# Three layout changes of an attention block: VectorE block transposes, or DMA through DRAM rows

### What is the reference?

```python
q = jnp.einsum('btc,hdc->bhtd', x, Wq)            # H = 16 heads, DH = 64
k = jnp.einsum('btc,hdc->bhtd', x, Wk)
gate_v = jnp.einsum('btc,hec->bthe', x, Ws)       # E = 8 experts
w, sel = jax.lax.top_k(gate_v, K)                 # K = 2
wsig = jax.nn.sigmoid(w)
oh = jax.nn.one_hot(sel, E, dtype=x.dtype)
mix_v = jnp.einsum('bthk,bthke->bthe', wsig, oh)
proj_v = jnp.einsum('btc,edc->bted', x, Wv)       # projected values
v = jnp.einsum('bthe,bted->bhtd', mix_v, proj_v)  # mixed values
scores = jnp.einsum('bhid,bhjd->bhij', q * scale, k)
probs = jax.nn.softmax(scores, axis=-1)
attn = jnp.einsum('bhij,bhjd->bihd', probs, v)    # attention results
gate_o = jnp.einsum('btc,hec->bthe', x, Wd)
_, sel_o = jax.lax.top_k(gate_o, K)
mask_o = jax.nn.one_hot(sel_o, E, dtype=x.dtype).sum(axis=3)
res = jnp.einsum('bthe,bthd,efd->bthf', mask_o, attn, Wo)
return res.sum(axis=2)
```

### What was edited?

The block transposes of psb, V2 and attn on VectorE are gone. Instead SyncE writes each tile to DRAM rows (`keep`, `put`, `store`; runs of 2 KB, 2 KB and 1 KB), and ScalarE's DMA queue reads them back in the new layout (`refetch`, `fetch`, `read`), each as four DMAs of 1,024 runs of 256 bytes. The reads are placed in the slots 12 (P2), 24 and 1 (v), 18.5 and 2.5 (A2b). The first `mix` moves from slot 13 to 13.5, `z` of the first sequence from 22.5 to 23.5 and its `out` from 27 to 28. Semaphores follow: s_p2 and s_A2 count 64 for each change of layout, s_v becomes two semaphores.

```diff
+        p_dram = nc.dram_tensor("proj_rows", [NP, P, NT * NE * DH], F32).ap()
+        v_dram = nc.dram_tensor("mixed_rows", [NP, 2, P, 32, DH], F32).ap()
+        a_dram = nc.dram_tensor("attn_rows", [NP, 2, P, 2, H * DH], F32).ap()
         gate_dram = nc.dram_tensor("gate_rows", [2, NSEQ, DM], F32).ap()
...
         plan(1.5, ("A2b", "attn", 1))
-        plan(3.5, ("A2b", "turn", 1))
+        plan(1.0, ("A2b", "store", 1, 3), scalar=2.5)
+        plan(2.5, ("A2b", "read", 1))
+        plan(1.0, ("A2a", "fetch", 1))
         plan(4.5, ("M2", "transpose"), scalar=5.0)
         plan(4.5, ("A2b", "spread", 1))
...
         plan(11.5, ("A0", "spread", 0))
+        for j in range(4):
+            plan(8.0 + j, ("A0", "keep", j))
+        plan(12.0, ("A0", "refetch"))
         for rc in range(4):
-            t = 13.0 + 2 * rc
+            t = 13.5 + 2 * rc
             plan(t, ("A0", "mix", rc, 0), scalar=t + 0.5)
             plan(t + 1, ("A0", "mix", rc, 1), scalar=t + 1.5)
+            for s in range(2):
+                plan(t + 1 + s, ("A0", "put", rc, s))
             if rc < 3:
                 plan(t + 1, ("A0", "spread", rc + 1))
+        plan(24.0, ("A0", "fetch", 0))
         plan(16.0, ("M0", "norm"))
         plan(17.0, ("M0", "scale"))
         plan(18.5, ("M0", "transpose"), scalar=19.0)
         plan(18.0, ("A2a", "attn", 0))
-        plan(18.5, ("A2a", "turn", 0))
+        for part in range(4):
+            plan(5.5 + 4 * part, ("A2a", "store", 0, part))
+        for part in range(3):
+            plan(21.5 + 4 * part, ("A2a", "store", 1, part))
+        plan(18.5, ("A2a", "read", 0))
         plan(20.5, ("A2a", "spread", 0))
         for j in range(4):
-            plan(22.5 + j, ("A2a", "z", 0, j), scalar=23.0 + j)
+            plan(23.5 + j, ("A2a", "z", 0, j), scalar=24.0 + j)
             plan(21.0 + j, ("M0", "project", j), vector=21.0 + j)
-        plan(27.0, ("A2a", "out", 0), vector=27.5)
+        plan(28.0, ("A2a", "out", 0), vector=28.5)
...
+                elif name == "keep":
+                    t = a[0]
+                    sp.wait_ge(s_ps.sem, s_ps.at(k, t + 1))
+                    sp.dma_start(p_dram[k, :, t * 512:(t + 1) * 512], psb[:, t * 512:(t + 1) * 512]).then_inc(s_pw.sem, 16)
+                elif name == "put":
+                    rc, s = a
+                    sp.wait_ge(s_v2.sem, s_v2.at(k, 2 * rc + s + 1))
+                    sp.dma_start(v_dram[k, s, :, 8 * rc:8 * rc + 8, :], V2[:, s, 8 * rc:8 * rc + 8, :]).then_inc(s_vw.sem, 16)
+                elif name == "store":
+                    s, part = a
+                    heads = slice(4 * part * DH, (4 * part + 4) * DH)
+                    sp.wait_ge(s_oa.sem, s_oa.at(k, 4 * s + part + 1))
+                    sp.dma_start(a_dram[k, s, :, :, heads], attn[:, :, :, :].rearrange("p b h d -> p b (h d)")[:, :, heads])\
+                        .then_inc(s_aw.sem, 16)
...
                 elif name == "mix":
                     rc, s = a
                     fill(b, s_v2, lag, 2 * rc + s + 1)
-                    pe.wait_ge(s_p2.sem, s_p2.at(k, 1))
+                    pe.wait_ge(s_p2.sem, s_p2.at(k, 64))
...
-                    pe.wait_ge(s_A2.sem, s_A2.at(k, s + 1))
+                    pe.wait_ge(s_A2.sem, s_A2.at(k, 64 * (s + 1)))
...
-                    pe.wait_ge(s_v.sem, s_v.at(k, s + 1))
+                    pe.wait_ge(s_v[s].sem, s_v[s].at(k, 64))
...
-                            act.wait_ge(s_v.sem, s_v.at(k - 1, 1))
-                        act.wait_ge(s_p2.sem, s_p2.at(k, 0))
+                            act.wait_ge(s_vw.sem, s_vw.at(k - 1, 128))
                     nc.scalar.activation(psb[:, t * 512:(t + 1) * 512], X[:, :], ACT.Copy).then_inc(s_ps.sem, 1)
                 elif name == "mix":
                     rc, s = a
                     act.wait_ge(s_vm.sem, s_vm.at(k, 2 * rc + s + 1))
-                    act.wait_ge(s_p2.sem, s_p2.at(k, 1))
-                    if (rc, s) == (0, 1):
-                        if is_pair(k - 1):
-                            act.wait_ge(s_v.sem, s_v.at(k - 1, 2))
+                    act.wait_ge(s_pw.sem, s_pw.at(k, 64))
...
+                elif name == "refetch":
+                    act.wait_ge(s_pw.sem, s_pw.at(k, 64))
+                    act.wait_ge(s_vm.sem, s_vm.at(k, 0))
+                    if is_pair(k - 2):
+                        act.wait_ge(s_res.sem, s_res.at(k - 2, 2))
+                    rows = p_dram[k].rearrange("(q r) (g d) -> q g r d", q=4, d=DH)
+                    for q in range(4):
+                        act.dma_start(P2[32 * q:32 * q + 32, :, :], rows[q]).then_inc(s_p2.sem, 16)
+                elif name == "fetch":
+                    s = a[0]
+                    act.wait_ge(s_vw.sem, s_vw.at(k, 128))
+                    if is_pair(k - 1):
+                        act.wait_ge(s_pv.sem, s_pv.at(k - 1, H * (s + 1)))
+                    rows = v_dram[k, s].rearrange("(q g) r d -> q r g d", q=4)
+                    for q in range(4):
+                        act.dma_start(v[32 * q:32 * q + 32, s, :, :], rows[q]).then_inc(s_v[s].sem, 16)
+                elif name == "read":
+                    s = a[0]
+                    act.wait_ge(s_aw.sem, s_aw.at(k, 64 * (s + 1)))
+                    act.wait_ge(s_z.sem, s_z.at(k, 4 * s))
+                    rows = a_dram[k, s].rearrange("(q r) b (h d) -> q (b h) r d", q=4, d=DH)
+                    for q in range(4):
+                        act.dma_start(A2b[32 * q:32 * q + 32, :, :], rows[q]).then_inc(s_A2.sem, 16)
...
-                    act.wait_ge(s_A2.sem, s_A2.at(k, s))
+                    act.wait_ge(s_aw.sem, s_aw.at(k, 64 * s))
...
-                    dve.wait_ge(s_ps.sem, s_ps.at(k, 4))
                     dve.wait_ge(s_vm.sem, s_vm.at(k, 0))
-
-                    if is_pair(k - 2):
-                        dve.wait_ge(s_res.sem, s_res.at(k - 2, 2))
-                    nc.vector.transpose(P2[:, :, :].rearrange("p r d -> p d r"), psb.rearrange("p (g d) -> p d g", d=DH))\
-                        .then_inc(s_p2.sem, 1)
...
-                elif name == "turn":
-                    s = a[0]
-                    dve.wait_ge(s_oa.sem, s_oa.at(k, 4 * s + 4))
-                    dve.wait_ge(s_z.sem, s_z.at(k, 4 * s))
-                    nc.vector.transpose(A2b[:, :, :].rearrange("p r d -> p d r"),
-                                        attn[:, :, :, :].rearrange("p b h d -> p d (b h)")).then_inc(s_A2.sem, 1)
...
-            def turn_values(k, s):
-                dve.wait_ge(s_v2.sem, s_v2.at(k, 8))
-                dve.wait_ge(s_pv.sem, s_pv.at(k, 0))
-                nc.vector.transpose(v[:, s, :, :].rearrange("p g d -> p d g"),
-                                    V2[:, s, :, :].rearrange("p r d -> p d r")).then_inc(s_v.sem, 1)
...
-                    if heads and i in (0, 5):
-                        turn_values(k, i // 5)
```

More of the change, by code:

```diff
@@ L212, in build @@
                                                                 sig("chosen"), sig("sg"), sig("mix"))
-        s_pp, s_ps, s_p2, s_mixT, s_bd, s_vm, s_v2 = (sig("pp", 4), sig("ps", 4), sig("p2"), sig("mixT"), sig("bd", 4),
+        s_pp, s_ps, s_p2, s_mixT, s_bd, s_vm, s_v2 = (sig("pp", 4), sig("ps", 4), sig("p2", 64), sig("mixT"), sig("bd", 4),
                                                       sig("vm", 8), sig("v2", 8))
-        s_v, s_hT2, s_cht, s_chc = sig("v", 2), sig("hT2"), sig("cht"), sig("chc")
+        s_v = [sig("v0", 64), sig("v1", 64)]
+        s_pw, s_vw, s_aw = sig("pw", 64), sig("vw", 128), sig("aw", 128)
+        s_hT2, s_cht, s_chc = sig("hT2"), sig("cht"), sig("chc")
         s_q, s_qs, s_sc, s_mx, s_ex, s_tp, s_pt, s_pv, s_oa = (sig("q", SLOTS // 2), sig("qs", SLOTS // 2), sig("sc", SLOTS), sig("mx", SLOTS),
@@ L221, in build @@
         s_xr, s_gb, s_rl, s_mo, s_moT, s_A2, s_bdo, s_z, s_zs, s_res, s_o1, s_ob, s_out = (
-            sig("xr", 32), sig("gb", 32), sig("rl", 2), sig("mo", 2), sig("moT", 2), sig("A2", 2), sig("bdo", 2), sig("z", 8),
+            sig("xr", 32), sig("gb", 32), sig("rl", 2), sig("mo", 2), sig("moT", 2), sig("A2", 128), sig("bdo", 2), sig("z", 8),
             sig("zs", 8), sig("res", 2), sig("o1", 2), sig("ob", 2), sig("out", 32))
```

### What did one profiled run look like?

How to read it: one execution, slowest core, us unless ns; L and a number is a source line. 1 busy time by engine, 2 the same in 40 slices (tenths; PEclk the granted TensorE clock), 3 DMA queues, 4 the chain that set the end, 5 groups by cost and what they waited for, 6 DMA issues and landing times.

```text
span 1854.9 us, 24410 instructions
## 1 busy us (share of the span) xinstructions
PE 1484.3 (80%) x8187; PEld 1137.2 (61%) x8187; DVE 1386.4 (75%) x1536; ACT 816.9 (44%) x1998; POOL 209.5 (11%) x68
## 2 busy tenths in 40 slices
PE   3356566878988889788977889788987889889997
PEld 2022243657766766667755767557766777778886
DVE  0399978898779886998769877898769777733542
ACT  1323213534545445444554445444554344535553
POOL 0000040003010210102000210102000210121000
PEclk9868668879988989899998989899998989989997
DMA  3131211211020210212011210201111210000000
GB/s 66 42 107 50 96 62 44 71 43 63 27 64 25 82 46 19 74 38 67 24 37 57 70 57 19 64 38 67 35 34 58 76 46 16 7 8 8 1 8 11
DMA packets 45098, 84.76 MB, mean 46 GB/s; under 512 B 6320, under 2 KB 27040, under 8 KB 44960
## 3 DMA queue, kind: packets, MB, share of 16 engines
q1 hardware_dynamic: 44960, 83.02, 13.8%
HBM read 78.27 MB, written 4.73 MB: 45 GB/s over the span
## 4 chain that ended last, share of the span: by engine, by line
PE 40%; DVE 27%; issue 24%; POOL 4%; ACT 2%; DMA 1%; DVEq 1%; SPq 1%; POOLq 0%; ACTq 0%
PE S L556 7%; PE Y L481 7%; PE O L579 5%; PE X L516 5%; POOL bd L1113 4%; DVE bx L930 4%; PE PT L565 3%; PE Q L547 3%; DVE bx L941 3%; PE X L535 2%; PE X L526 2%; DVE qs L1057 2%; DVE v L1051 2%; DVE bx L934 2%; DVE nmax L1062 2%
## 5 line engine op out<-in xcount | busy, mean ns | idle before, releaser
L1062 DVE TENSOR_REDUCE nmax<-S 128x2 f32<-128x512 f32 x256 | 174.7, 683 | 242.6 <-PE S L556 228.0
L556 PE MATMUL S<-hT,qs 128*128 128x256 f32 x1024 | 288.2, 407 | 69.2 <-DVE qs L1057 68.4
L579 PEld LDWEIGHTS O<-v,PTs 128*128 128x128 f32 x2048 | 278.6, 200 | 84.7 <-issue 65.3
L481 PE MATMUL Y<-bx,cst 128*128 128x512 f32 x512 | 290.4, 697 | 41.5 <-DVE bx L941 41.5
L757 ACT ACTIVATE Pm<-S,nmax 128x256 f32<-128x256 f32 x512 | 236.9, 470 | 182.5 <-DVE nmax L1062 180.7
L934 DVE TENSOR_TENSOR_SCAN bx<-dA,bx 128x1024 f32<-128x1024 f32 x128 | 303.1, 2368 | 13.1
L579 PE MATMUL O<-v,PTs 128*128 128x64 f32 x2048 | 270.7, 277 | 15.6 <-DVE v L1051 15.5
L556 PEld LDWEIGHTS S<-hT,qs 128*128 128x128 f32 x1024 | 187.5, 203 | 95.2 <-DVE qs L1057 75.6
L694 ACT ACTIVATE dA<-dt,a_neg 128x510 f32<-128x510 f32 x256 | 169.7, 715 | 94.7 <-DVE bx L934 94.5
L481 PEld LDWEIGHTS Y<-bx,cst 128*128 128x128 f32 x512 | 109.5, 224 | 165.7 <-issue 125.3
L516 PE MATMUL X<-P,bd 128*128 128x64 f32 x1024 | 152.1, 313 | 61.8 <-POOL bd L1113 59.3
(11 more groups left out here) (124 smaller groups left out, 1637.9 us busy)
## 6 DMA issues: line engine op xcount, KB each, us to landing
Bb<-bc_rows SPq DMA_DIRECT2D x64, 512.0 KB, 3.7
Cb<-bc_rows SPq DMA_DIRECT2D x64, 512.0 KB, 4.0
xa<-in_L_attn_x SPq DMA_DIRECT2D x8, 256.0 KB, 4.3
xb<-in_L_attn_x SPq DMA_DIRECT2D x8, 256.0 KB, 2.9
x_rows<-x SPq DMA_DIRECT2D x8, 256.0 KB, 2.0
xr<-x_rows SPq DMA_DIRECT2D x16, 128.0 KB, 3.1
out_x<-ob SPq DMA_DIRECT2D x16, 128.0 KB, 1.9
ga<-gate_rows SPq DMA_DIRECT2D x8, 128.0 KB, 3.3
```

What stands on the lines that cost most here:

```text
L481: last = nc.tensor.matmul(Y[m][:, :], ident, bx[:, c % 3, j, :], start=(c < 2 and j == 0), stop=(c >= NCH - 2 and j == 1))
L556: last = nc.tensor.matmul(S[i % 2][:, it * L:(it + 1) * L], qs[:, i // 2 % 2, i % 2, it * P:(it + 1) * P], hT2[:, s * L:(s + 1) * L], star ...
L579: last = nc.tensor.matmul(O[:, o:o + DH], PTs[:, i % 2, jt, it * P:(it + 1) * P], v[:, s, jt * H + h, :], start=(jt == 0), stop=(jt == 1))
L1062: nc.vector.tensor_reduce(nmax[:, i % 2, :], S[i % 2][:, :].rearrange("p (i j) -> p i j", i=2), AX.X, ALU.max, negate=True).then_inc(s_mx. ...
```

### What were the times without the change?

| what | value |
|---|---|
| median time, three runs | 1858.88 us |
| time of the profiled execution | 1856.66 us |
| span of the profiled execution | 1854.9 us |
| TensorE busy | 1484.3 us, 80% |
| VectorE busy | 1386.4 us, 75% |
| ScalarE busy | 816.9 us, 44% |
| mean granted clock of TensorE | 0.886 |
| share of the 16 DMA engines, queue q1 | 13.8%, 44,960 packets, 83.02 MB |
| chain that ended last, by engine | PE 40%, DVE 27%, issue 24%, POOL 4%, ACT 2%, DMA 1% |
| one iteration, between two like pieces of the chain (the 0.81 us piece of `beats`, at 1006.29 and at 1216.84 us) | 210.5 us |

### What was predicted before the run?

VectorE was taken to bind a pair's first third, with TensorE nearly as full later. Per pair 14 us off and 12 + 4 + 1 = 17 us added, net 3 us, 24 us over eight pairs: 1883 us, range 1785 to 2010.

### Faster or slower?

Faster: a run takes 4.4% less time than it did.

The changed kernel took 1782.89 us (median of four runs, 1772.35 to 1783.36) against 1861.3 us (four runs, 1858.63 to 1866.09): a ratio of 0.956, 95% interval 0.952 to 0.9605. It is 78 us faster; 24 us slower had been forecast.

The account below looks back on a forecast made before the run.

Parts of the forecast that it names:

- -14 + 17 = +3: Per pair in the steady state: 14 us of transposes off the path, 17 us of DMA waits added, net 3 us slower.
- VectorE binds the first third, and three turns, 12 us, are on the path there.: First third of a pair, VectorE 49.8 of 52 us busy: removing two turns of v and one of A2b saves 12 us.
- The turn of P2 and the other turn of A2b lie where TensorE is as full, so 2 of 7.9 us count.: Later in a pair, TensorE nearly as full as VectorE: removing these two turns, 7.9 us, saves only 2 us.
- one window of 52 us: Profile stretch later in a pair, TensorE busy 45.0 of 52 us, taken to show TensorE nearly as full as VectorE.
- A read of 1 MB takes 19 to 26 us.: Each of five reads per pair, 4,096 pieces of 256 bytes, scaled from Wq's load: 95 to 130 us of DMA.
- P2 is used 10 us after its fetch, and TensorE waits 8 to 16 us for it.: P2 fetched in slot 12, used in slot 13.5: TensorE waits 8 to 16 us, counted as 12 us per pair.
- The reads of v and A2b queue, and z waits 4 us.: Fetches from slots 1 and 2.5, first z in slot 6.5: two reads need 38 to 52 us against 36; 4 added.
- ScalarE may be held a little, 1 us.: ScalarE issues the five reads of a pair and may be held by that: 1 us per pair added.
- Loads of Bb and Cb cost nothing.: Loads of 3.7 us sharing the DMA engines, issued about two chunks ahead: nothing added.
- The prediction's own way to the other side: Small pieces move at half the assumed time, nothing waits, 12 us per pair come off: 1765 us; chance of faster 0.37.

### Why was the prediction wrong?

Some words first: an iteration handles one pair of sequences in each stage and starts here at the copy `chosen_c`; a spread is GpSimd's writing of the block-diagonal weights, without which neither the mixing of values (mix) nor that of outputs (z) can start; a turn is a block transpose on VectorE.

The main cause of the measured outcome: four of the five turns, 16.3 us a pair, lay in a stretch that VectorE binds up to the first mix, and the reads that replace them took half the time assumed and were mostly hidden. Without the turns and without their DMAs, on the moved slots, the kernel took 1711.7 us, where the same kernel with the turns took 1839.8: 128 us for them. The DMAs gave 71 us back, and the moved slots alone were worth 21 us (1860.9 to 1839.8). -21 - 128 + 71 = -78. Per iteration: -4.4 - 18.6 + 10.8 = -12.2 us, where I had forecast -14 + 17 = +3.

- *VectorE binds the first third, and three turns, 12 us, are on the path there.* Right. With v alone by DMA the kernel took 1801.7 us, 59 us less, which is 8.4 us a pair for seven periods. With A2b alone by DMA the stretch from the spread for z to the first spread for mix was 4.0 us shorter, for a turn of 3.6 us.
- *The turn of P2 and the other turn of A2b lie where TensorE is as full, so 2 of 7.9 us count.* Wrong for P2's, and this is the first step that failed. P2's turn does not lie there: it ends the stretch that VectorE binds, directly ahead of mixT's turn, for which GpSimd's first spread waits, and for that all mixes. VectorE's timeline in the kernel before:

```profile
1029.87 4.29 DVE L1003 STREAM_TRANSPOSE P<-V 128x2048 f32<-128x2048 f32 x1
1034.07 1.02 DVE L1006 STREAM_TRANSPOSE mixT<-lz 128x512 f32<-128x512 f32 x1
```

  and the same iteration in two windows, from its start to that spread and on to its end (length, busy us and instructions of PE, PEld, DVE, ACT and POOL, granted clock, DMA share, GB/s):

```profile
952.07:1035.34 83.27, 64.34 (x372) 50.53 (x372) 78.08 (x92) 38.88 (x102) 4.69 (x3) 0.92 0.17 56
1035.34:1162.58 127.24, 112.08 (x645) 87.14 (x644) 96.09 (x99) 61.31 (x146) 21.87 (x6) 0.92 0.14 44
```

  VectorE is busy for 94% of the first window and TensorE for 77%; in the second it is 76% and 88%. I had taken one window of 52 us that starts behind P2's turn for all that follows the first third. From the start of the iteration to the first spread of a mix it was 84.0 us and is 67.4 in the changed kernel: 16.6 us less for the four turns ahead of it, 16.3 us together. A2b's other turn lies behind that spread, where taking the turns off gave 0.8 us in all: for this one the forecast was about right. The relief was 18.6 us an iteration, not 14.
- *A read of 1 MB takes 19 to 26 us.* About twice too long: this is the most mis-sized term. From the first of its four issues to the last landing a read took 10.0 us (median of 40, 8.1 to 14.5), those of P2 in the four iterations 11.1 to 11.3. A piece of 256 bytes cost 30 ns of an engine. I had scaled a load of the setup, which landed among others in flight at that time.
- *P2 is used 10 us after its fetch, and TensorE waits 8 to 16 us for it.* Direction right, size half, and that by two errors against each other: the read took 11 us and not 19 to 26, but it was issued only some 6 us before the point at which the first mix starts when there are no DMAs. The second spread of a mix comes 6.7 us later after the first than without DMAs (20.5 against 13.8 us), 5.2 later than in the kernel before. With P2 alone by DMA the same 5 us show, and they cancel what its turn had cost: 1830.9 us against 1839.8 with the moved slots, with runs that overlap.
- *The reads of v and A2b queue, and z waits 4 us.* (Reads of 38 to 52 us against 36 us of cover would have made 2 to 16.) Not in the steady state: A2b landed 7.8 to 27.6 us ahead of the first z that needs it, no wait of TensorE for v's reads is among the trace's waits, and both intervals ahead of the first mix were about as short as with no DMAs (15.9 and 51.5 us against 15.1 and 51.5). Only the last pair, with nothing to hide behind, waited 11.9 us for A2b. From the last `chosen_c` on, the kernel takes 144.0 us, against 134.7 before and 126.8 with neither turns nor DMAs: 17 of the 71 us lie there, and the sum had nothing for the last pair.
- *ScalarE may be held a little, 1 us.* The hold was longer, what it cost was near that. A read's four issues took 4.6 us of ScalarE's queue (median), five reads 23 us a pair; yet letting SyncE issue them was worth only about 12 to 16 us in the whole kernel (1766.6 us), 1.5 to 2 us a pair, since the wait for P2's data lay right behind it. The Trainium skill, "DMA: Bandwidth & Descriptors", section "Issuing engines are not separate DMA queues", says that issuing from several engines only saves the time of the sequencer, "which is usually small relative to the DMA itself". For a single DMA the trace agrees, 1.1 us of issue on average (160 in 176 us) beside 6.4 us to landing; for four in a row, 4.6 us beside the 10.0 of the read, it was not small.
- *Loads of Bb and Cb cost nothing.* Right: in the changed kernel they landed after 4.5 and 5.6 us, and the chunks on VectorE show no wait for them among the idle times.
- *The moved slots* were not in the sum at all, without a reason given. Alone they were worth 21 us.

So, per iteration, 4.6 us of relief were missing, 6.2 us of cost were too many, and 4.4 us of the slots were left out: 15.2 us, the way from +3 to -12.2. The prediction's own way to the other side, pieces at half the assumed time and 12 us off per pair, named the size that came out, but only in part for its reason: something did wait, for P2, and a larger relief and the slots paid for it.

Three things stay open. Which of the moved entries gives the 21 us: A2b alone by DMA moved only z and out, P2 alone only mix, and both shorten the same last stretch of the iteration, so the gain seems shared, but neither was moved without its DMA. How the price of 10.8 us an iteration splits beyond the 6.7 at P2: 0.8 us more ahead of the first spread, 2.4 before the next z's spread and 2.5 to the next start, less 1.7 between. And how much of the relief and of the price is the granted clock (0.91 before, 0.96 without turns and DMAs, 0.93 in the changed kernel) rather than a wait: the same matmul records took 714, 675 and 698 us over four iterations, and no run separates the two.

### What carries over to other kernels?

For an instruction on a shared in-order engine, ask what stands right behind it and who waits for that, not how full the other engines are in the stretch: a turn of 4.3 us that "nobody waited for" delayed the 1 us turn behind it, on which a whole phase hung. A DMA in place of an instruction is nearly free where its result is wanted well after it can land, and costs what is missing where it is wanted sooner: a read took 8 to 15 us from its first issue; here v's and A2b's were hidden in the steady state, P2's was not, and neither was A2b's in the last pair. Changes of a tightly coupled pipeline don't add: price each alone and together, and try the new placement without the change it was made for.

### What did the runs show of the hardware?

Small pieces cost less than forecast each, and more per byte than large ones. ScalarE's queue moved pieces of 256 bytes at 30 ns each (17.6% of 16 x 1781.6 us over 166,400), 8.4 bytes per ns; SyncE's queue in the same run moved packets of 1.6 KB on average at 86 ns (23.0% over 76,192), 19 bytes per ns. The Trainium skill, "DMA: Bandwidth & Descriptors", section "Why small descriptors are slow (HBM only)", names two costs of small pieces, of which it puts a number on one, an overhead of 27% for 256 bytes. The factor per byte here was 2.3, though between two queues with different traffic, so it doesn't measure what that number of the Trainium skill stands for.

The issue of a DMA is not short when several follow each other. In the changed kernel one of A2b's took between 0.3 and 4.7 us of ScalarE's sequencer, median 0.9. Which state of the queue makes it 4.7 no run shows.

VectorE can be held by GpSimd. Timeline of VectorE in the kernel before, two times the same instruction, the second beside the spread that ran from 1035.34 to 1039.70 us:

```profile
1023.01 1.22 DVE L930 TENSOR_TENSOR bx<-dtx,Bb 128x1024 f32<-128x1024 f32 x1
...
1036.70 4.08 DVE L930 TENSOR_TENSOR bx<-dtx,Bb 128x1024 f32<-128x1024 f32 x1
```

1.22 us became 4.08 us, and the held one ended 1.08 us after the spread did. The trace has more of them. Of the 256 products of two f32 tiles at lines 930 and 941 in the kernel before, seven took 4.07 to 4.20 us: each had begun 0.9 to 1.5 us after a spread had, and each ended 1.08 us after that spread's end, as if it had waited for the spread and then run at its usual length. The other 249 took at most 1.35 us. Not every product beside a spread was held, and reductions, copies and block transposes beside one kept their usual times (0.7, 0.7 and 3.6 us). No run took the spreads away, so the cause rests on these coincidences in time; seven holds are some 20 us of VectorE.

TensorE's clock was the higher the fuller it was, in the three kernels compared: with the transposes on VectorE, TensorE busy 85% of four iterations, the mean granted clock was 0.91 of the full 2.4 GHz, with DMAs (88%) 0.93, with neither (90%) 0.96, and the same matmul records took 714, 698 and 675 us. Which of the two brings the other about these figures do not tell.
